# Softmax denominators from one summed tile, four query copies instead of eight, and input loads issued by three engines

### What is the reference?

```python
H, NH, HD, INTER = 512, 16, 32, 1376        # x: (16, 112, 512), context: (16, 375, 512), float32
hs = layernorm(x)
q, k, v = hs @ Wq.T + bq, ctx @ Wk.T + bk, ctx @ Wv.T + bv        # split into 16 heads of 32
scores = clip(q @ k.T / sqrt(HD), -50, 50)                        # masked positions: -10000, clipped to -50
probs = softmax(scores)
probs = probs / (probs.sum(-1) + 1e-8)
delta = layernorm(rs * ((probs @ v) @ Wo.T + bo)) * gamma + beta
x = x + tanh(g_xattn) * delta
xn = layernorm(x)
h = silu(xn @ lut[gate_idx].T) * (xn @ lut[up_idx].T)             # lut has 16 values; indices (1376, 512)
x = x + tanh(g_ffn) * (h @ lut[down_idx].T)
```

### What was edited?

Four things are changed together. The denominator of a unit comes from one tile `total`, the sum of its three clipped probability tiles, which GpSimd computes with two additions; TensorE multiplies only this with the ones, four matmuls for a unit instead of twelve. `q_blk` is laid out with the batch elements side by side and filled by four DMA copies, issued ahead of gamma, beta, bo and wo. The loads are split: SyncE issues the weights and the second context, ScalarE the first context, x, bk and bq, and GpSimd, after the second slice of keys' weights and context has landed, the second index load, the small constants and bv. Last, four early feed-forward tiles instead of six, a new order of units, and new slots in the three tables. (OWN is empty, so that FIRST is all zeros and the branch for chunks expanded by GpSimd alone never runs; it is left out here.)

```diff
-EARLY = 6
+EARLY = 4
 DOWN = 2
-DOWNS = 6
+DOWNS = 4
...
 ORDER = (
-    "k00 k01 k02 k03 hs0 hs1 q0 q1 q2 q3 v00 v01 v02 s00 s01 s02 s03 pv00 v10 pv01 s04 k10 s05 pv02 k11 pv03 "
-    "s10 v11 o0 v12 k12 k13 s11 s12 s13 pv10 pv11 s14 xn0 s15 f0 pv12 pv13 f1 f2 o1 f3 f4 f5 d0 d1 d2 d3 d4 "
-    "xn1 d5").split()
-
-ACT_AT = {"k00": 8, "k01": 8, "k02": 8, "k03": 8, "hs0": 8, "tanh": 8, "hs1": 8, "q0": 10, "q1": 11, "q2": 12, "q3":
-    13, "v00": 15, "v01": 17, "v02": 19, "s00": 20, "s01": 20, "s02": 20, "s03": 22, "v10": 24, "s04": 26,
-    "s05": 28, "k10": 28, "k11": 30, "s10": 33, "v11": 34, "v12": 39, "k12": 41, "k13": 42, "s11": 43, "s12":
-    43, "s13": 45, "s14": 47, "xn0": 47, "s15": 48, "f0": 48, "f1": 52, "f2": 53, "f3": 57, "f4": 58, "f5": 59,
-    "xn1": 62, "silu0": 63, "silu1": 65, "silu2": 67, "silu3": 69, "silu4": 71, "silu5": 73, "silu6": 75,
-    "silu7": 78, "silu8": 82, "silu9": 85, "silu10": 86}
-DVE_AT = {"stats": 3, "clip00": 20, "clip01": 20, "clip02": 20, "pv00": 22, "clip03": 22, "pv01": 25, "clip04": 26,
-    "clip05": 28, "pv02": 28, "pv03": 31, "clip10": 33, "ln00": 36, "ln01": 37, "ln02": 39, "ln03": 40, "ln04":
-    41, "ln05": 42, "clip11": 43, "clip12": 43, "pv10": 45, "clip13": 45, "pv11": 45, "clip14": 46, "clip15":
-    48, "f0": 48, "pv12": 49, "pv13": 50, "f1": 51, "f2": 53, "ln10": 55, "ln11": 56, "f3": 56, "ln12": 57,
-    "f4": 57, "ln13": 57, "ln14": 58, "f5": 58, "ln15": 58, "hid0": 63, "hid1": 65, "hid2": 67, "hid3": 69,
-    "hid4": 71, "hid5": 73, "hid6": 75, "hid7": 78, "hid8": 82, "hid9": 86, "hid10": 86}
-POOL_AT = {"root": 3, "norm": 3, "load2": 4, "load3": 5, "load4": 6, "consts": 7, "affine": 14, "beta0": 15, "beta1":
-    15, "load5": 15, "bv00": 23, "load6": 23, "bv01": 23, "bv02": 25, "bv03": 27, "load7": 27, "ln00": 27,
-    "ln01": 27, "ln02": 27, "ln03": 31, "ln04": 31, "ln05": 31, "ln06": 31, "bv10": 31, "load8": 31, "bv11": 31,
-    "bv12": 35, "bv13": 35, "ln10": 35, "ln11": 35, "ln12": 35, "ln13": 35, "ln14": 35, "ln15": 35, "ln16": 35}
+    "k00 k01 k02 k03 hs0 hs1 q0 q1 q2 q3 v00 v01 s00 v02 s01 s02 s03 pv00 pv01 s04 s05 k10 pv02 k11 pv03 s10 "
+    "s11 o0 v10 v11 v12 s12 pv10 k12 k13 pv11 s13 s14 s15 xn0 pv12 f0 pv13 f1 o1 f2 f3 d0 d1 d2 d3 xn1").split()
+
+ACT_AT = {"k00": 8, "k01": 8, "k02": 8, "hs0": 8, "k03": 8, "hs1": 8, "tanh": 8, "q0": 8, "q1": 9, "q2": 10, "q3": 11,
+    "v00": 14, "v01": 16, "s00": 17, "v02": 18, "s01": 19, "s02": 20, "s03": 22, "s04": 23, "s05": 23, "k10":
+    25, "k11": 27, "s10": 29, "s11": 30, "v10": 34, "v11": 36, "v12": 38, "s12": 39, "k12": 41, "k13": 42,
+    "s13": 44, "s14": 45, "s15": 46, "xn0": 46, "f0": 48, "f1": 50, "f2": 54, "f3": 55, "xn1": 60, "silu0": 61,
+    "silu1": 63, "silu2": 65, "silu3": 67, "silu4": 69, "silu5": 72, "silu6": 76, "silu7": 79, "silu8": 83,
+    "silu9": 86, "silu10": 86}
+DVE_AT = {"stats": 6, "clip00": 17, "clip01": 19, "clip02": 20, "pv00": 21, "clip03": 21, "pv01": 21, "clip04": 22,
+    "clip05": 23, "pv02": 25, "pv03": 27, "clip10": 29, "clip11": 30, "ln00": 31, "ln01": 32, "ln02": 34,
+    "ln03": 35, "ln04": 36, "ln05": 37, "pv10": 39, "clip12": 39, "pv11": 42, "clip13": 44, "clip14": 45,
+    "clip15": 46, "pv12": 46, "f0": 47, "pv13": 48, "f1": 49, "ln10": 52, "ln11": 53, "f2": 53, "ln12": 54,
+    "f3": 54, "ln13": 54, "ln14": 55, "ln15": 56, "hid0": 61, "hid1": 63, "hid2": 65, "hid3": 67, "hid4": 69,
+    "hid5": 72, "hid6": 76, "hid7": 79, "hid8": 83, "hid9": 86, "hid10": 86}
+POOL_AT = {"root": 3, "norm": 3, "load2": 3, "load3": 4, "load4": 4, "consts": 7, "load5": 17, "sum00": 20, "affine":
+    20, "sum01": 20, "bv00": 20, "beta0": 20, "bv01": 20, "beta1": 20, "sum02": 20, "sum03": 20, "bv02": 20,
+    "load6": 20, "bv03": 22, "sum10": 25, "ln00": 27, "ln01": 27, "ln02": 27, "load7": 27, "ln03": 27, "ln04":
+    27, "ln05": 27, "ln06": 27, "sum11": 28, "bv10": 28, "bv11": 30, "sum12": 31, "load8": 31, "sum13": 31,
+    "bv12": 31, "bv13": 31, "ln10": 35, "ln11": 35, "ln12": 35, "ln13": 35, "ln14": 35, "ln15": 35, "ln16": 35}
...
-        q_blk = sb("q_blk", [P, B, NG, 2 * S])
+        q_blk = sb("q_blk", [P, NG, B, 2 * S])
...
+        total = sb("total", [TP, 2, GC])
...
                 sp.dma_start(lut[:, 0:LUT], ins["lut"]).then_inc(lut_loaded, 16)
                 for k in range(KT):
                     sp.dma_start(wk[:, k, :], ins["wk"][:, k, :]).then_inc(wk_loaded[k], 16)
-                    sp.dma_start(ctx[0][:, k, :], ins["ctx"][0, :, k, :]).then_inc(wk_loaded[k], 16)
-                    if k == 1:
-                        sp.dma_start(x[:], ins["x"].rearrange("(b s) h -> s b h", b=B)).then_inc(x_loaded, 16)
-                sp.dma_start(bk[:], ins["bk"]).then_inc(bk_loaded, 16)
                 sp.dma_start(wq[:], ins["wq"]).then_inc(w_loaded["wq"], 16)
-                sp.dma_start(bq[:], ins["bq"]).then_inc(bq_loaded, 16)
-                for tile, name in ((mask[:], "mask"), (gates[:, 0:1], "g_xattn"), (gates[:, 1:2], "g_ffn"),
-                                   (res[:, 0:1], "res")):
-                    sp.dma_start(tile, ins[name]).then_inc(consts_loaded, 16)
-                sp.dma_start(bv[:], ins["bv"]).then_inc(bv_loaded, 16)
                 sp.dma_start(wv[:], ins["wv"]).then_inc(w_loaded["wv"], 16)
                 sp.dma_start(ctx[1][:], ins["ctx"][1]).then_inc(ctx1_loaded, 16)
+
+                for m in range(KT):
+                    emptied(sp, f"q{m}")
+                sp.wait_ge(pool_set, 4)
+                for j in range(HG):
+                    rows = slice(j * HD, (j + 1) * HD)
+                    sp.dma_start(q_blk[rows, :, :, j % 2 * S:(j % 2 + 1) * S], q_t[rows, :, :, :]).then_inc(q_placed, 16)
                 for tile, name in ((gamma, "gamma"), (beta, "beta"), (bo, "bo")):
                     sp.dma_start(tile[:], ins[name]).then_inc(rows_loaded, 16)
                 sp.dma_start(wo[:], ins["wo"]).then_inc(w_loaded["wo"], 16)
-
-                emptied(sp, f"q{KT - 1}")
-                sp.wait_ge(pool_set, 4)
-                for b in range(B):
-                    for j in range(HG):
-                        rows = slice(j * HD, (j + 1) * HD)
-                        sp.dma_start(q_blk[rows, b, :, j % 2 * S:(j % 2 + 1) * S], q_t[rows, :, b, :]).then_inc(q_placed, 16)
...
-                        pe.wait_ge(q_placed, 16 * B * HG)
+                        pe.wait_ge(q_placed, 16 * HG)
...
-                        for part in range(2):
-                            for t in range(TT):
-                                for j in range(HG):
-                                    left = ones_v[:] if part else val[b][:, t, HG * g + j, :]
-                                    mm = nc.tensor.matmul(to[j * HD:(j + 1) * HD, part * S:(part + 1) * S], left,
-                                                          prob[:, TT * (u % PROB_BUFS) + t, j * S:(j + 1) * S],
-                                                          start=(t == 0), stop=(t == TT - 1), tile_position=(0, j * HD))
+                        for t in range(TT):
+                            for j in range(HG):
+                                nc.tensor.matmul(to[j * HD:(j + 1) * HD, 0:S], val[b][:, t, HG * g + j, :],
+                                                 prob[:, TT * (u % PROB_BUFS) + t, j * S:(j + 1) * S],
+                                                 start=(t == 0), stop=(t == TT - 1), tile_position=(0, j * HD))
+                        pe.wait_ge(summed, u + 1)
+                        for j in range(HG):
+                            mm = nc.tensor.matmul(to[j * HD:(j + 1) * HD, S:2 * S], ones_v[:], total[:, u % 2, j * S:(j + 1) * S],
+                                                  start=True, stop=True, tile_position=(0, j * HD))
                         mm.then_inc(unit_mm, 1)
...
+                for k in range(KT):
+                    act.dma_start(ctx[0][:, k, :], ins["ctx"][0, :, k, :]).then_inc(wk_loaded[k], 16)
+                    if k == 1:
+                        act.dma_start(x[:], ins["x"].rearrange("(b s) h -> s b h", b=B)).then_inc(x_loaded, 16)
+                act.dma_start(bk[:], ins["bk"]).then_inc(bk_loaded, 16)
+                act.dma_start(bq[:], ins["bq"]).then_inc(bq_loaded, 16)
                 act.wait_ge(pool_set, 1)
...
-                        pool.wait_ge(stair_done, last + 1)
+                        pool.wait_ge(base_done, last + 1)
...
+                def sums(b, g):
+
+                    u = NG * b + g
+                    if u >= 2:
+                        done(pool, f"pv{(u - 2) // NG}{(u - 2) % NG}")
+                    tiles = [prob[:, TT * (u % PROB_BUFS) + t, :] for t in range(TT)]
+                    pool.wait_ge(clipped, DOUBLES * b + (TT * g + 1) // 2 + 1)
+                    nc.gpsimd.tensor_tensor(total[:, u % 2, :], tiles[0], tiles[1], ALU.add).then_inc(half_summed, 1)
+                    pool.wait_ge(half_summed, u + 1)
+                    pool.wait_ge(clipped, DOUBLES * b + (TT * g + 2) // 2 + 1)
```

(43 more changed lines are left out.)

### Where does the old version spend its time?

One profiled execution on the slowest core, in us unless ns is written; L12 is line 12 of the kernel. 1 busy time (PEld: TensorE's weight loads), 2 busy tenths in 40 slices (PEclk: granted clock), 3 DMA queues, 4 the chain that ended last, 5 costly groups with the idle time before them and its releaser, 6 DMA issues.

```text
span 177.8 us, 2659 instructions; the slowest of 8 cores (173.0 to 177.8 us)
## 1 busy us (share of the span) xinstructions
PE 147.1 (83%) x976; PEld 98.1 (55%) x976; DVE 134.4 (76%) x163; ACT 127.8 (72%) x152; POOL 62.8 (35%) x90
## 2 busy tenths in 40 slices
PE   0393984999678996999997499895999999995991
PEld 0251544964266564634566389475358788874750
DVE  4425234587539999899998996999969999999313
ACT  3331566797829899899889988698579999898000
POOL 6402981009999952901476219102300000000000
PEclk9999697899969999999999999999699999999997
DMA  3999999996106006001500060000000000000003
GB/s 72 154 214 201 299 301 203 200 256 167 45 7 116 6 5 111 4 0 13 104 0 4 0 120 0 4 0 0 2 0 0 4 0 0 0 0 6 0 0 103
DMA packets 6113, 12.09 MB, mean 68 GB/s; under 512 B 2707, under 2 KB 3347, under 8 KB 5716
## 3 DMA queue, kind: packets, MB, share of 16 engines
q1 hardware_dynamic: 4804, 7.65, 15.2%
q0 software_dynamic: 1296, 4.26, 14.5%
HBM read 15.25 MB, written 0.46 MB: 88 GB/s over the span
## 4 chain that ended last, share of the span: by engine, by line
PE 50%; DVE 18%; ACT 9%; DMA 8%; SPq 7%; issue 6%; DVEq 0%
PE bank_pair L372 19%; PE bank_pair L504 14%; DVE weights L630 13%; DMA res<-in_res 8%; PE bank_pair L519 7%; PE bank_pair L484 4%; ACT prob L573 4%; ACT ramp_ps L538 4%; DVE inv_den L678 3%; PE bank_pair L433 2%; SPq L341 2%; SPq L333 2%; PE bank_pair L463 2%; SPq L332 1%; DVE prob L714 1%
## 5 line engine op out<-in xcount | busy, mean ns | idle before, releaser
L630 DVE SCALAR_TENSOR_TENSOR weights<-ramp_ps,height,weights 128x1010 f32<-128x1010 f32 (+1 forms) x85 | 102.6, 1231 | 21.8 <-ACT ramp_ps L538 12.6
L538 ACT ACTIVATE ramp_ps<-idx,shift,slope 128x1010 f32<-128x1010 uint16 (+1 forms) x85 | 98.0, 1170 | 21.2 <-DVE weights L630 16.1
L504 PEld LDWEIGHTS bank_pair<-hs_t,weights 128*128 128x128 f32 (+1 forms) x176 | 26.2, 188 | 8.0 <-issue 4.7
L504 PE MATMUL bank_pair<-hs_t,weights 128*128 128x112 f32 (+2 forms) x176 | 28.0, 311 | 1.9 <-DVE weights L630 1.9
L782 POOL TENSOR_SCALAR weights<-idx 128x1010 f32<-128x1010 uint16 (+1 forms) x17 | 18.2, 1071 | 21.4 <-DMA idx<-in_idx 20.4
L384 PE MATMUL bank_pair<-ctx,wk 128*128 128x375 f32 x32 | 14.7, 629 | 10.4 <-DMA ctx<-in_ctx 10.4
L372 PE MATMUL bank_pair<-wv,ctx 128*125 128x512 f32 x48 | 21.5, 596 | 0.0
L787 POOL TENSOR_SCALAR weights<-weights,anchor 128x1010 f32<-128x1010 uint16 (+1 forms) x17 | 19.3, 1145 | 1.0 <-POOL weights L782 0.2
L384 PEld LDWEIGHTS bank_pair<-ctx,wk 128*128 128x128 f32 x32 | 7.9, 252 | 16.6 <-DMA ctx<-in_ctx 11.0
L573 ACT ACTIVATE prob<-bank_pair,mask_bias 125x448 f32<-125x448 f32 x24 | 13.6, 632 | 3.3 <-PE bank_pair L433 3.3
L519 PE MATMUL bank_pair<-weights,q_t 128*112 128x512 f32 (+1 forms) x32 | 15.4, 593 | 0.0
(11 more groups left out here) (83 smaller groups left out, 131.9 us busy)
## 6 DMA issues: line engine op xcount, KB each, us to landing
idx<-in_idx POOLq DMA_DIRECT2D x8, 505.0 KB, 8.1
wk<-in_wk SPq DMA_DIRECT2D x4, 256.0 KB, 9.4
wq<-in_wq SPq DMA_DIRECT2D x1, 1024.0 KB, 14.7
wv<-in_wv SPq DMA_DIRECT2D x1, 1024.0 KB, 15.2
wo<-in_wo SPq DMA_DIRECT2D x1, 1024.0 KB, 27.2
ctx<-in_ctx SPq DMA_DIRECT2D x4, 187.5 KB, 10.6
ctx<-in_ctx SPq DMA_DIRECT2D x1, 750.0 KB, 20.2
x<-in_x SPq DMA_DIRECT2D x1, 448.0 KB, 12.0
```

Source lines behind the costliest of these rows:

```text
L504: mm = nc.tensor.matmul(bank[part][0:w, first * S:ROWS], weights[:, at:at + w], xf_t[:, k, first:B, :].rearrange("p b s -> p (b s)"), star ...
L538: nc.scalar.activation(ramp_ps[at % 2][:, 0:width(n)], chunk_idx(n), ACT.Relu, bias=shift[:, k:k + 1], scale=slope[:, k:k + 1]).then_inc(r ...
L630: nc.vector.scalar_tensor_tensor(chunk_w(n), ramp_ps[at % 2][:, 0:width(n)], height[:, k:k + 1], chunk_w(n), ALU.min, ALU.subtract if k == ...
```

### What were the times without the change?

| | before |
|---|---|
| time, median of 2 runs | 186.47 us (183.38 to 189.55) |
| time of the profiled execution | 179.71 us |
| span of the profiled execution, slowest core | 177.8 us (cores 173.0 to 177.8) |
| granted TensorE clock, cores | 0.949 to 0.968 |
| TensorE matmul busy | 147.1 us, 83% |
| VectorE busy | 134.4 us, 76% |
| ScalarE busy | 127.8 us, 72% |
| GpSimd busy | 62.8 us, 35% |
| DMA moved | 12.09 MB |

### What was predicted before the run?

The weights' expansion on VectorE was taken as the bound, so only idle time of the start could return. Terms -7 + 3.7 + 1 = -2.3 us, with some loads' idle about -3.5 us, gave 183 us, range 177.5 to 188.5.

### Faster or slower?

The kernel now needs 4.7% more time.

| | before | after |
|---|---|---|
| time, median of all runs | 188.86 us (10 runs, 178.80 to 190.33) | 188.27 us (11 runs, 187.08 to 202.55) |
| ratio after to before | | 1.047, 95% interval 1.039 to 1.055: slower |
| profiled execution, its time | 179.71 us | 187.88 us |
| span, slowest core | 177.8 us (cores 173.0 to 177.8) | 185.8 us (cores 181.0 to 185.8) |
| granted TensorE clock, cores | 0.949 to 0.968 | 0.885 to 0.930 |

The change made the kernel slower by 4.7%, where 3.5 us less were forecast.

The account below looks back on a forecast made before the run.

Parts of the forecast that it names:

- most hides behind merges, I count 1 us: In each attention unit, the wait for GpSimd's two additions, about 1.1 us each by estimate, was counted as 1 us lost.
- Two early tiles less: In the tail, four early feed-forward tiles instead of six move work into TensorE's tail; counted as 0.
- The start: Ahead of the query matmuls, constants on another queue and one index load out of the way were counted as 2 us.
- The query copies' issue: Before the scores, four copies halve the 6.92 us issue, about 3.5 us; scores should begin near 43, 7 us earlier.
- three merges still owed: In the new slots the scores' exponentials come three merges sooner (17 for 20); 3 x 1.23 = 3.7 us are owed later.
- Two thirds of the ones matmuls: In the denominators on TensorE, these matmuls go: at most 4 us of 6.1 us busy, off the path.
- The rival of the prediction: At the start and in attention, GpSimd begins chunk 0 and input norm late, its sums hold exponentials: 189 us; slower had 0.15.

### Why was the prediction wrong?

It forecast 183 us and gave slower than 2% a chance of 0.15; the ratio was 1.047. That the measured 188.27 us still lies within its range (177.5 to 188.5 us) is luck: it started from 186.47 us, the median of two executions of 183.38 and 189.55 us, and the kept runs of that kernel lie near 180 us.

**The main cause is the sums on GpSimd, and the step that failed is the one on their wait: "most hides behind merges, I count 1 us".** Taking the sums out, with the index load early in both kernels, moved the ratio from 1.035 to 1.007, 2.8 points or 5.0 us (6.6 us between the medians of the kept runs, 187.0 and 180.4 us). The step looked at the length of one addition (estimated 1.1 us; measured 1.14 us, up to 1.40 us) and at VectorE, which has merges to do meanwhile. It did not look at TensorE, which waited 1.42 and 2.20 us for the sums of the first two units. In the traces of those two kernels, scores begin within 0.5 us of each other, the first three reciprocals come 2.0, 3.8 and 5.0 us later with the sums, the input of the second batch element's feed-forward 6.6 us later, and what follows is equally long. Everything that TensorE then gives to ScalarE and VectorE comes later, and these two work in order.

TensorE's granted clock between 50 and 80 us was 0.73 to 0.89 on the eight cores, where before it was 0.95 to 1.00, that is, it spent more of the stretch at the lower of its two levels (1.2 instead of 2.4 GHz). It returned to 0.94 to 1.00 without the sums. But it had fallen on five cores before the first wait for a sum, and it falls for a shorter time without the sums too, so that they prolong the low clock and do not begin it; and since the kernel with sums also has a third of the ones matmuls, the wait is not shown to be the reason. How much of the 5 us is clock and how much is the wait itself was not separated; one piece that can be read is the first output projection, 5.49 us on the slowest core instead of 3.69 us. Parts of the mechanism, each against the kernel without sums, cost less: the same additions with nobody waiting 1.8 points, the same waits with one-column additions 0.7 points.

**Two early tiles less were counted as 0; the new schedule as a whole cost about 2.6 points.** That is the difference in ratio (1.007 against 0.981) between two kernels that are alike but for the order, slots and number of early tiles, or 3.1 us between the medians of their kept runs; the intervals overlap a little. The traces show it on every core: from xn1 (the input of the second batch element's feed-forward) to the last result 49.7 to 50.5 us against 44.4 to 46.8 us with the old schedule, while xn1 came 2.0 us earlier. The old plan had TensorE compute tiles 4 and 5 of the first batch element, and the early down products, while it waited for the second layer norm. Without them it idled 4.38 us on one core, ran the first two tiles of the tail in 6.34 us instead of 3.79 us, and had two whole tiles more in it. The prediction took TensorE's busy time as no bound because VectorE was the fuller engine. In the tail both bind by turns: in the kernel after, VectorE and ScalarE wait 7.1 and 7.0 us for TensorE's gate and up products (before 5.0 and 5.3 us).

**The start was to give 2 us for the query matmuls; it took about 3 us.** On the slowest cores they began at 28.88 us, before at 28.95 us. But the prediction had read the latest of the eight cores: before the change they began at 24.4 to 29.0 us, median 26.0 us, after it at 28.0 to 30.5 us, median 29.2 us. The wait for the constants did go away, and the keys were done 2.2 us earlier (medians 21.2 and 23.4 us). Other waits took its place. ScalarE's ramps 6 and 7 stood ahead of the evictions of the keys and waited 4.88 us on the slowest core for the index load that had been put behind wk, and GpSimd's input norm was done at 24.4 us instead of 20.1 us. With that load early again the evictions waited for bk (up to 5.2 us) and the norm stayed late, and the kernel went only from 1.047 to 1.035, within the intervals. The Trainium skill (DMA: Bandwidth & Descriptors, Issuing engines are not separate DMA queues) says that DMAs of different issuing engines share the same 16 DMA engines, so that only the time of issuing is saved. The trace agrees with that: SyncE issued its last wk slice by 4.0 us instead of 7.1 us, and a slice then took 8.7 us to land, before 9.4 us.

**The query copies' issue was sized well, the lead they give was not.** Issue took 2.64 us instead of 6.92 us, where half was forecast, and scores began at 44.42 us where 43 was forecast. But 50.09 us, from which 7 us were counted, was again the latest core: over the eight cores scores began at 46.8 us before (median) and at 44.4 us after, 2.4 us earlier. That was gone at the first reciprocal (57.6 us, before 56.2 us); at the third the kernel was 2.9 us behind. The loads and the four copies without the rest measured 0.981 of the time before (0.956 to 1.007; 177.3 against 179.1 us by the medians of the kept runs), so that a gain of theirs isn't secured. The 3.7 us counted for three merges still owed were taken by no run alone.

**Two thirds of the ones matmuls, off the path:** right that they were no gain, 6.1 us of busy time became 3.9 us, and TensorE waited 4.0 us for the sums.

The rival of the prediction was near what happened: GpSimd late with chunk 0 (merges from 15.2 us instead of 8.6 us) and with the norm, and its sums holding ScalarE's exponentials (1.48 us behind the first denominators, 3.08 us of waiting for scores behind the second), for 189 us; measured 188.27 us. It says nothing of the longer tail, so that its number is in part luck too. The profile had the conditions for it: a new engine in each unit's chain and little slack in TensorE.

### What carries over to other kernels?

When work moves from a busy engine to an idle one, price the round trip on the consumer's side: here 2.2 us of TensorE's matmuls were saved and 4.0 us of waiting came in their place, with a granted clock of 0.73 to 0.89 instead of 0.95 to 1.00 between 50 and 80 us. A bound by one engine does not make the others' work free; where two engines feed each other in order, work that filled a gap of the second (the early tiles) is worth more than its busy time says. And behind a wait that is taken away, look for the next one in the same queue before the gain is booked: constants, then the index load, then bk. Last, read the moment from which a gain is counted on all cores: the slowest core of a kernel can be the latest of eight at that moment, and here that made 5.7 us out of 2.4 us.

### What did the runs show of the hardware?

The granted clock of TensorE fell without any long wait: on the slowest core between 54.0 and 54.5 us, where the waits before it, within a stretch of narrow matmuls, were 1.14 and 1.05 us. How long it stayed low differed with what followed. Between 50 and 80 us it was 0.95 to 1.00 before, 0.73 to 0.89 with the sums (where waits of 1.42 and 2.20 us came next), 0.94 to 1.00 with the same waits behind additions of one column and twelve ones matmuls for a unit; the eight matmul instructions of one set of denominators took 0.60 us at 56.68 us and 0.38 us at 67.80 us. The eight cores of one execution, with the same program, differ in it, and the slowest core was the one with the lowest mean clock (0.885, 185.8 us).

VectorE's clips beside a GpSimd pass took 1.34 to 1.49 us where 0.62 us is usual, on four of twelve occasions.
